# A graph attention layer: the first block of edges is gathered from x itself in the prologue

## The edit

- The source indices of block 0 are loaded first, turned by TensorE and kept; GpSimd gathers the 17 chunks of block 0 out of x, un-normalised, in the prologue. Behind the flag VectorE measures each gathered row, ScalarE normalises it, and VectorE takes its s. The gather of block 0 from the table falls away.
- `slot_free` is signalled for slot 1 as soon as the nine late dots that read it are done, for slots 2 and 3 after all.
- In the prologue GpSimd takes s of three tiles for groups 2 and 3 only; VectorE takes these for groups 0 and 1, and its order is new. The differences of the sortedness test move from GpSimd to VectorE.
- At the end some parts of the sums are cut and placed otherwise.

```diff
+    FROM_POOL = 2
-    ON_DVE = NT - ON_PE - ON_POOL
+    behind_pe = list(range(ON_POOL + ON_PE, NT))
+    dve_columns = [list(range(ON_POOL)) + behind_pe] * FROM_POOL + [behind_pe] * (NS - 1 - FROM_POOL) + [list(range(in_group[NS - 1]))]
...
+                    sp.dma_start(first_src[:], src[0:G * CH].rearrange("(g p) -> g p", p=CH)).then_inc(first_in, 16)
                     load(0)
...
+                    pool.wait_ge(first_kept, 1)
+                    for j in range(G):
+                        pool.indirect_dma_start(out=rows[:, 0, j, 0:F], **on_row(x, index[:, 0, j:j + 1])).then_inc(gathered[0], 16)
                     pool.wait_ge(line_in, 48)
-                    nc.gpsimd.tensor_tensor(rise[:, 0], line_f[:, 1:EP + 1], line_f[:, 0:EP], ALU.subtract).then_inc(rises, 1)
-                    nc.gpsimd.tensor_tensor(rise[:, 1], line_f[:, HALO:EP + HALO], line_f[:, 0:EP],
-                                            ALU.subtract).then_inc(rises, 1)
+                    cast(1)
                     pool.wait_ge(uv_bc_kept, 1)
-                    dots(0)
-                    dots(1)
-                    cast(1)
                     dots(2)
                     cast(0)
-                    for k in range(3, NS - 1):
-                        dots(k)
+                    dots(3)
...
-                    for n in range(2):
-                        nc.scalar.copy(index[:, n, :], src_all[:, G * n:G * n + G]).then_inc(index_made, 1)
+                    nc.scalar.copy(index[:, 1, :], src_all[:, G:2 * G]).then_inc(index_made, 1)
...
+                    dve.wait_ge(first_in, 16)
+                    nc.vector.tensor_copy(first_f[:], first_src[:]).then_inc(first_cast, 1)
+                    dve.wait_ge(first_turned, 1)
+                    nc.vector.tensor_copy(index[:, 0, :], turn_ps[:, NP, 0:G]).then_inc(first_kept, 1)
...
-                    spread(1, 2)
-                    roots(1, 2)
+                    spread(1, NS)
                     dve.wait_ge(uv_summed, 1)
                     nc.vector.tensor_copy(uv_col[:].rearrange("p f s -> p (f s)"), uv_ps).then_inc(uv_kept, 1)
-                    for j in range(ON_DVE):
-                        dot(0, j)
+                    for j in range(4):
+                        measure(2, j)
+                    roots(1, 2)
+                    dots(0)
+                    spread(2, 3)
+                    roots(2, 3)
                     dve.wait_ge(wt_turned, 1)
                     nc.vector.tensor_copy(WT[:].rearrange("p a f -> p (a f)"), wt_ps[:]).then_inc(wt_kept, 1)
-                    spread(2, 3)
-                    roots(2, 3)
-                    for j in range(ON_DVE):
-                        dot(1, j)
+                    dots(1)
                     spread(3, 4)
                     roots(3, 4)
                     spread(4, NS)
+                    dots(2)
+                    roots(4, NS)
                     edges()
-                    for j in range(ON_DVE):
-                        dot(2, j)
-                    roots(4, NS)
-                    for j in range(ON_DVE):
-                        dot(3, j)
-                    for j in range(in_group[4]):
-                        dot(4, j)
+                    dots(3)
+                    dots(4)
...
                     pool.sem_inc(pool_at, 1)
+                    if k.i is None and k.c == 0:
+                        return
...
                     sums(w, 0)
-                    sums(w, 1)
                     turn_top(k)
                     turn_agg(k.plus(-2))
-                    outer(k.plus(-2))
+                    sums(w, 1)
                     sums(w, 2)
                     sums(w, 3)
+                    outer(k.plus(-2))
...
                 def body():
+                    act.wait_ge(raw_var, 1)
+                    nc.scalar.activation(raw["std"], raw["var"], ACT.Sqrt).then_inc(raw_std, 1)
+                    act.wait_ge(raw_shift, 1)
+                    for j in range(G):
+                        nc.scalar.activation(rows[:, 0, j, 0:F], rows[:, 0, j, 0:F], ACT.Relu, bias=raw["shift"][:, j:j + 1],
+                                             scale=raw["rstd"][:, j:j + 1]).then_inc(raw_h, 1)
                     act.wait_ge(one_set, 1)
                     one_hots(Step(0))
...
+                    s_side = acc[:, 1, 0:F]
+                    nc.vector.tensor_copy(s_side, uv_bc[:, 0, :]).then_inc(s_side_kept, 1)
+                    in_slot_1 = sum(t < G for t in late_d)
...
+                    for n in range(in_slot_1):
+                        late(n)
+                    dve.wait_ge(d_made, in_slot_1)
+                    dve.sem_inc(slot_free, 1)
+                    dve.wait_ge(gathered[0], 16 * G)
+                    for j in range(G):
+                        nc.vector.bn_stats(raw_stats[:, j, :], rows[:, 0, j, 0:F]).then_inc(raw_measured, 1)
+                    dve.wait_ge(raw_measured, G)
...
+                    late(in_slot_1)
+                    dve.wait_ge(raw_std, 1)
...
+                    for n in range(in_slot_1 + 1, len(late_d)):
+                        late(n)
                     dve.wait_ge(d_made, len(late_d))
-                    dve.sem_inc(slot_free, UNROLL - 1)
+                    dve.sem_inc(slot_free, UNROLL - 2)
+                    dve.wait_ge(s_side_kept, 1)
+                    for j in range(G):
+                        dve.wait_ge(raw_h, j + 1)
+                        if j >= 2:
+                            dve.wait_ge(raw_s, j - 1)
+                        nc.vector.tensor_tensor_reduce(product[:, j % 2, :], rows[:, 0, j, 0:F], s_side, 1.0, 0.0,
+                                                       ALU.mult, ALU.add, rows[:, 0, j, S:S + 1]).then_inc(raw_s, 1)
+                    dve.wait_ge(raw_s, G)
```

More of the change, by code:

```diff
@@ L75, in gnn_kernel @@
     NT, GRP = 10, 5
+    NP, ON_PE, ON_POOL = 2, 4, 3
+    FROM_POOL = 2
     QN = 128
@@ L83, in gnn_kernel @@
     assert NS == 5
-    NP, ON_PE, ON_POOL = 2, 4, 3
-    ON_DVE = NT - ON_PE - ON_POOL
+    behind_pe = list(range(ON_POOL + ON_PE, NT))
+    dve_columns = [list(range(ON_POOL)) + behind_pe] * FROM_POOL + [behind_pe] * (NS - 1 - FROM_POOL) + [list(range(in_group[NS - 1]))]
+    dve_upto = [sum(len(c) for c in dve_columns[:k]) for k in range(NS + 1)]
     FULL = 128
@@ L137, in gnn_kernel @@
         assert (UNROLL - 1) * G >= TQ and FULL == QN
+        raw_stats = sb("raw_stats", [CH, G, 6], F32)
+        raw = {k: sb(f"raw_{k}", [CH, G], F32)[:] for k in (
+            "gap", "gap2", "total", "sq", "sq_all", "var", "std", "inv", "ratio", "step", "rstd", "shift")}
         wide_set = sem("wide_set")
@@ L163, in gnn_kernel @@
             iota_i = sb("iota_i", [CH, 3 * WN], I32, ctx)
+            first_src = sb("first_src", [G, CH], I32, ctx)
+            first_f = sb("first_f", [G, CH], F32, ctx)
             pad_16 = sb("pad_16", [G, CH], I16, ctx)
@@ L199, in gnn_kernel @@
             src_kept = sem("src_kept", ctx)
+            first_in = sem("first_in", ctx)
+            first_cast = sem("first_cast", ctx)
+            first_turned = sem("first_turned", ctx)
+            first_kept = sem("first_kept", ctx)
             sums_linked = sem("sums_linked", ctx)
@@ L237, in gnn_kernel @@
             line16_out = sem("line16_out", ctx)
-            rises = sem("rises", ctx)
             lows = sem("lows", ctx)
@@ L295, in _ @@
                     line_of = lambda a: a.rearrange("(p k) -> p k", p=PN)
-                    sp.wait_ge(line16_made, 1)
+                    sp.wait_ge(line16_made, 2)
                     sp.dma_start(line_of(dst16_pad[CH:CH + E]), line16[:]).then_inc(line16_out, 16)
@@ L303, in _ @@
                         sp.wait_ge(s_kept, k + 1)
-                        sp.wait_ge(dots_made, ON_DVE * (k + 1))
-                        sp.wait_ge(pool_dots, k + 1)
+                        sp.wait_ge(dots_made, dve_upto[k + 1])
+                        if k >= FROM_POOL:
+                            sp.wait_ge(pool_dots, k + 1 - FROM_POOL)
                         store(NT * k, NT * k + NT)
                     for j, upto in ((0, GRP), (GRP, in_group[NS - 1])):
-                        sp.wait_ge(dots_made, ON_DVE * (NS - 1) + upto)
+                        sp.wait_ge(dots_made, dve_upto[NS - 1] + upto)
                         store(NT * (NS - 1) + j, NT * (NS - 1) + upto)
@@ L336, in dots @@
                         pool.wait_ge(h_made, NT * k + ON_POOL)
-                        if k:
-                            pool.wait_ge(pool_dots, k)
+                        if k > FROM_POOL:
+                            pool.wait_ge(pool_dots, k - FROM_POOL)
                         t = NT * k
@@ L342, in dots @@
                         for n, half in enumerate((128, 64, 32, 16, 8, 4, 2, 1)):
-                            pool.wait_ge(pool_product, 8 * k + n + 1)
+                            pool.wait_ge(pool_product, 8 * (k - FROM_POOL) + n + 1)
```

(93 more changed lines are left out.)

## What the kernel has to compute

```python
h = jnp.maximum(_layernorm(x, axis=-1), 0.0)
z = h @ W.T
logits = z[src] @ a_src + z[dst] @ a_dst + e_feat @ a_e
e = jax.nn.leaky_relu(logits, 0.2)
m = jax.ops.segment_max(e, dst, num_segments=N)
ex = jnp.exp(e - m[dst])
denom = jax.ops.segment_sum(ex, dst, num_segments=N)
out = x + jax.ops.segment_sum((ex / denom[dst])[:, None] * z[src], dst, num_segments=N)
```

## The kernel as it stood

| | |
|---|---|
| time, median of 3 | 1121.08 us |
| profiled execution | 1119.69 us, its span 1117.9 us |
| GpSimd (POOL) busy | 816.5 us, 73% |
| TensorE (PE) busy | 868.4 us, 78% |
| VectorE (DVE) busy | 795.2 us, 71% |
| ScalarE (ACT) busy | 482.8 us, 43% |
| the chain that ended last | POOL 66%, issue 22%, PE 2%, DVE 2% |

### Profiler output for the unedited kernel

The page is one execution under the profiler, slowest core; times in us unless marked ns, Lnnn a source line. Parts: engine busy times, 40 slices in busy tenths (PEclk is TensorE's granted clock), DMA queues, the critical chain, the costliest instruction groups (busy, mean ns, idle before and its releaser), DMA issues.

```text
span 1117.9 us, 16776 instructions
## 1 busy us (share of the span) xinstructions
PE 868.4 (78%) x4809; PEld 698.0 (62%) x4809; DVE 795.2 (71%) x2543; ACT 482.8 (43%) x716; POOL 816.5 (73%) x887
## 2 busy tenths in 40 slices
PE   4505787878888888787788788788788878878777
PEld 4504666766766666666676576576666666656555
DVE  6756767866866776876786686686777677677584
ACT  5737434434533533533543443453453353354330
POOL 6377777777777777777777777777777777777771
PEclk8556899999889889899898999989889889989999
DMA  9595575576566566556557556556656656656642
GB/s 318 208 217 156 156 197 162 158 184 176 157 173 186 157 166 194 156 160 198 158 159 199 159 158 188 171 155 181 180 155 171 190 155 165 196 155 166 193 115 55
DMA packets 173401, 193.00 MB, mean 173 GB/s; under 512 B 124202, under 2 KB 138173, under 8 KB 172864
## 3 DMA queue, kind: packets, MB, share of 16 engines
q0 software_dynamic: 39888, 109.82, 35.8%
q1 hardware_dynamic: 133488, 82.88, 25.6%
HBM read 179.55 MB, written 13.09 MB: 172 GB/s over the span
## 4 chain that ended last, share of the span: by engine, by line
POOL 66%; issue 22%; PE 2%; DVE 2%; DMA 1%; ACT 0%; POOLq 0%; DVEq 0%; SPq 0%; ACTq 0%
POOL gathered_rows L955 66%; PE acc L997 2%; DVE product L1373 1%; DMA d_line<-d_all 1%; DMA d_rows<-d_line 0%; PE z_ps L1034 0%; ACT apart L1128 0%; DMA gathered_rows<-node_table,index 0%; POOLq L61 0%; POOLq L952 0%; DVE wts L1237 0%; DVE ef_a L1202 0%; DVEq L875 0%; ACT aggT L1159 0%; POOLq L833 0%
## 5 line engine op out<-in xcount | busy, mean ns | idle before, releaser
L955 POOL DMA_INDIRECT gathered_rows<-node_table,index x831 | 786.5, 946 | 266.0 <-issue 252.5
L997 PE MATMUL acc<-gathered_rows,wts 128*128 128x257 f32 x2758 | 722.3, 419 | 134.4 <-DVE wts L1237 121.7
L997 PEld LDWEIGHTS acc<-gathered_rows,wts 128*128 128x128 f32 x2758 | 564.5, 211 | 247.0 <-DVE wts L1237 130.9
L1237 DVE TENSOR_SCALAR wts<-held_ps,rel,ex 128x128 f32<-128x128 f32 x1340 | 431.6, 401 | 18.3 <-ACT ex L1139 18.2
L1128 ACT ACTIVATE apart<-dst_bc,id_now 128x2176 bf16<-128x2176 int16 x147 | 184.2, 1315 | 12.4 <-DMA dst_wide<-in_dst 9.5
L1133 ACT ACTIVATE is_dst<-apart,one_col 128x2176 bf16<-128x2176 bf16 x147 | 184.2, 1315 | 2.1
L1139 ACT ACTIVATE ex<-below 128x17 f32<-128x17 f32 x50 | 10.9, 218 | 304.8 <-DVE below L1332 262.0
L1149 ACT ACTIVATE agg<-acc,den 128x256 f32<-128x256 f32 x48 | 22.7, 473 | 241.2 <-DVE den L1250 241.2
L1267 DVE TENSOR_TENSOR r<-gathered_rows,ee 128x17 f32<-128x17 f32 (+2 forms) x50 | 9.2, 184 | 148.4 <-DMA gathered_rows<-node_table,index 148.4
L1311 DVE TENSOR_TENSOR_SCAN fwd<-cut,turn_bank 17x191 f32<-17x191 f32 x50 | 27.0, 539 | 57.1 <-PE turn_bank L1012 57.1
L1202 DVE TENSOR_TENSOR ef_a<-ef,held_ps 128x1088 f32<-128x1088 f32 x49 | 62.0, 1265 | 0.0
(11 more groups left out here) (127 smaller groups left out, 437.1 us busy)
## 6 DMA issues: line engine op xcount, KB each, us to landing
dst_bc<-dst_pad SPq DMA_DIRECT2D x49, 544.0 KB
ef<-in_edge_attr SPq DMA_DIRECT2D x48, 544.0 KB
gathered_rows<-node_table,index POOLq DMA_INDIRECT x831
x_now<-in_x SPq DMA_DIRECT2D x48, 128.0 KB
out<-o SPq DMA_DIRECT2D x48, 128.0 KB
x_all<-in_x SPq DMA_DIRECT2D x9, 640.0 KB, 9.7
node_table<-gathered_rows SPq DMA_DIRECT2D x4, 1290.0 KB
dst_wide<-in_dst SPq DMA_DIRECT2D x47, 17.0 KB
```

The costliest lines, as they stand in the source:

```text
L955: pool.indirect_dma_start(out=rows[:, s, j, :], **on_row(table, index[:, s, j:j + 1])).then_inc(done, 16)
L997: mm = nc.tensor.matmul(acc[:, w.c % 2, 0:F + 1], wts[:, n, :], rows[0:CH, chunk // G % UNROLL, chunk % G, 0:F + 1], start=(n == first), s ...
L1237: ins = nc.vector.tensor_scalar(wts[:, n, :], ids[:, at:at + WN], rel[:, h, b:b + 1], ex[:, h, b:b + 1], ALU.is_equal, ALU.mult)
```

## Timing with the edit

Run time stayed within half a per cent, up by 0.15%.

The changed kernel takes 1122.11 us (median of 20 runs, 1120.45 to 1124.42), the kernel before 1120.80 us (20 runs, 1119.33 to 1122.60): ratio 1.0015, 95% interval 1.0009 to 1.0021. It is 1.3 us slower, by little but clearly. Of the two executions whose traces are read here, that of before lay near the fast edge of its runs (1119.69 us) and that of after near the slow edge (1123.99 us); their spans, 1117.9 and 1122.3 us, differ by more than the medians do.

What follows compares the result with a forecast made beforehand. GpSimd's gathers were taken to bound the kernel; nearly all of the 21.3 us saved is given back by idling, leaving 1121.1 - 1.1 - 1.0 - 1.0 = 1118.0 us, with 1113.5 to 1122 in 8 of 10 cases.

Steps and rivals of the forecast that it cites:

- the stall: GpSimd before block 2: idles about 17 us for its index list, giving back nearly all of the 21.3 us.
- the prologue: VectorE's prologue: loses a 3.60 us wait, gains six dots (2.1 us), inputs share the DMA; 1 us gain counted.
- The later list: ScalarE's copy of block 2's index list: some 8.5 us later, at 97.8, 1.1 us ahead of 98.91.
- the 3.1 forecast: Whole kernel: three small gains, 1.1 us at block 2's start, 1.0 in the prologue, 1.0 in the tail.
- The tail: End of kernel: an outer product (1.13 us) moves behind the last sums; gain about 1 us.
- The rival that the prediction named: Prologue: early gathers delay x's loads by some 5 us more than VectorE gains, giving 1124 us; slower: 0.11.

## Looking back

### Why the prediction was right on the stall and wrong on the prologue

**Main cause of the outcome.** Seventeen gathers left GpSimd's run, which issues one each 1.25 us: 21.3 us less work on the engine that bounds the kernel. All of it came back, because GpSimd can't start block 2 before ScalarE has copied that block's index list, and ScalarE copies it only after the node terms d have been through DRAM and after it has built the masks of a step. Until now that copy was ready 9.63 us before its use and cost nothing; GpSimd, now earlier, idled 16.4 us for it. With the lists of blocks 2 and 3 copied first thing behind the flag, and nothing else changed, the kernel took 1108.12 us, 0.9905 times the kernel before.

So the time goes by when that list is there, and not by when block 1, the new first, starts: its wait for nine dots ahead of it is hidden in the 16.4 us. The copy came 10.13 us later: 8.3 us for new work put among the late dots (the dot products that VectorE takes behind the flag to complete d), 2.71 us for a prologue that ended later, less 0.89 us for a shorter way through DRAM. It had been 9.63 us ahead of its use, and the gather starts 0.96 us behind it: 10.13 - 9.63 + 0.96 = 1.46 us later at block 2's first gather (98.91 to 100.37). The measured medians moved by 1.31.

**The stall, as forecast.** The prediction said that GpSimd would idle about 17 us before block 2 and that nearly all of the 21.3 us would be given back: 16.41 us were measured. It took this from one row of the trace before: the list of block 2 was copied at 89.28 us, only 9.6 us ahead of its use, while GpSimd was about to arrive some 20 us earlier. Both ends of the stall came later than forecast, block 1 at 62.9 us instead of 59 and block 2 at 100.37 instead of 97.8, in the main for one reason, the late prologue, so the length fits better than either end.

**The later list, nearly as forecast.** 8.5 us more were counted up to the end of the late dots, for the statistics of block 0's rows and what belongs to them. The dots ended 11.01 us later (67.08 to 78.09), 2.71 of it the prologue's, so 8.3 us. The d round trip was a little shorter (11.60 us from the last dot to TensorE, 12.49 before), and the copy came at 99.41. The prediction took the copy's start for the gather's; the gather started 0.96 us behind it.

**The prologue: the step that failed.** The prediction counted a gain of 1 us: 3.6 us of wait saved on VectorE, 2.1 us of dots added, about half a microsecond for loads that share the DMA with the early gathers. Measured was a loss of 2.71 us (the path behind the flag started at 57.01 us instead of 54.30; 3.5 us by the one other trace with this prologue), so the term was off by 3.7 us and had the wrong sign. With it put right the forecast's sum is 1121.7 us instead of 1118.0, and without the tail's 1 us, judged below, 1122.7. The part that was mis-sized is the shared DMA: without the early gathers, the order else unchanged, the path started at 53.10 us, so the new order gained 1.2 us, near the 1.5 counted, and the early gathers cost 3.9 us instead of half a microsecond. The windows of the trace before, between 10 and 25 us, already showed that there was no room. Their columns: stretch, length, busy us of TensorE, its weight loads, VectorE, ScalarE and GpSimd (instructions), granted clock, DMA share, GB/s.

```profile
10.00:15.00 5.00, 3.83 (x15) 2.66 (x13) 4.09 (x15) 3.88 (x8) 4.47 (x4) 1.00 1.01 412
15.00:20.00 5.00, 1.27 (x11) 1.03 (x11) 4.69 (x26) 3.64 (x9) 4.69 (x6) 0.69 1.01 410
20.00:25.00 5.00, 5.00 (x24) 5.00 (x25) 1.40 (x7) 3.04 (x8) 4.31 (x9) 0.50 1.06 260
```

The DMA is full (share 1.01 to 1.06), so there was no room for the bytes of the early gathers; they could only push loads back. In the changed kernel, from 4 to 33 us, the queues moved (packets, MB, share of the 16 engines):

```profile
q1 hardware_dynamic: 2854, 7.85, 78.1%
q0 software_dynamic: 816, 2.23, 23.2%
```

2.23 MB at some 400 GB/s are 5.6 us, by estimate; the target list was there 6.47 us later than without the early gathers (32.76 us instead of 26.29). The Trainium skill says in its page DMA: Bandwidth & Descriptors, section "Issuing engines are not separate DMA queues", that DMAs from different engines run on the same 16 DMA engines and interleave. The trace agrees: the gathers (q0) took 23.2% of those engines, and the loads with the first stores of the table (q1) kept 78.1%.

The prediction looked for the damage at the loads of x. It fell in the main on the load behind them in the queue, the target list, which reached GpSimd's cast at 32.76 us. From there it spread by order, not by data: TensorE's turns (transposes) of that list stand in its queue ahead of the turns of group 2, ScalarE's copies wait for those, and behind them in ScalarE's queue stand the normalising of groups 2 and 3 and the roots of group 4, for which VectorE waits. The waits of the changed kernel show this way, engine by engine:

```profile
34.16 0.93 PE L431 MATMUL wt_ps<-ident,rows_f 83*128 83x83 f32 x5 [4.94 <-POOL rows_f L345]
...
36.66 0.59 ACT L476 COPY hT<-turn_ps 128x512 f32<-128x512 f32 x1 [2.77 <-PE turn_ps L409]
...
37.78 0.42 DVE L536 CUSTOM_DVE_ANT_0 junk<-gathered_rows,uv_bc_ps 128x256 f32<-128x256 f32 x1 [1.12 <-ACT gathered_rows L470]
...
40.82 0.22 DVE L616 RECIPROCAL norm_ps<-std 128x10 f32<-128x10 f32 x1 [1.15 <-ACT std L465]
```

Three runs bear out where the delay came from. Without the early gathers the kernel took 1117.78 us, 0.9978 times the kernel before, with the path at 53.10 us. With gathers of 64 bytes for an edge instead of 1,024 the path started at 53.67. With the list loaded ahead of the last group of x it started at 54.55, 2.46 us sooner than in the changed kernel. The last two kernels took 1118.43 us each, in a single run, beside 1120.12 us of the kernel before: with the prologue about as early as before, the change is a gain, if one of 1.7 us and not of the 3.1 forecast.

**The tail: smaller than forecast.** 1 us was counted for the outer product that moved. From the last gather's issue to the last output row's start it is 18.95 us in the kernel before (1094.53 to 1113.48) and 18.95 us in the changed one (1098.69 to 1117.64); in the run of the new order without early gathers it is 18.09. So 0 to 0.9 us. The row of the kernel before:

```profile
1113.48 0.48 DVE L1289 SCALAR_TENSOR_TENSOR o<-z_ps,den,x_now 128x256 f32<-128x256 f32 x1 [1.74 <-PE z_ps L1034]
```

**The range.** The upper end of 1113.5 to 1122 us left 4 us above the forecast, and the shared DMA, which had not been worked out, took 3.4 of them by itself (3.9 us instead of 0.5); 1122.11 us lies just above it. The rival that the prediction named, a slower kernel because the early gathers hold up the loads, is the one that happened, though by way of the list more than of x, and smaller than the 1124 us given for it.

**What stays open.** Why the kernel with the lists copied early gains 12 us over the kernel before and not more was not tested by a run of its own. In its trace VectorE waited 8.6 us for gathers instead of 140.4, and 176.0 us instead of 59.0 for TensorE's turn of r (the sums that the attention weights start from), so as far as waits tell its steps bind about as much as GpSimd does; but that execution took 1105.56 us, and what made the median 1108.12 was not seen. Of the early gathers' traffic, bytes and packets were not told apart.

### What to carry to other kernels

When work is taken off the engine that bounds a kernel, write down for its next instructions everything that they wait for and when each comes. Here a list with 9.6 us to spare became a wait of 16.4 us, as the engine arrived some 15 us earlier and the list came 10 us later. A small copy that needs no late data belongs at the head of its engine's queue, not behind work that waits for DRAM. And before a transfer is moved into another stage, read that stage's DMA share: where it is 1.0, divide the bytes by the GB/s in that row and ask which loads stand last in the queue and who waits behind them.

### What the runs showed of the hardware

One instruction of GpSimd hides how long its transfer runs. A gather is 0.95 us long in the trace, and its data land 2.8 us after issue (the median that the trace of the changed kernel gives). The Trainium skill's page Perfetto Trace Analysis, section "DMA Instruction — SWDGE (GPSIMD)", says that the profiled end is that of writing descriptors, not of moving data; these numbers agree.

The pace at which GpSimd issued gathers hardly moved with what the DMA did. Among 64-byte rows, 1,024-byte rows in a prologue whose DMA was full, and table rows later on, the median gather took 944 to 949 ns of GpSimd's time. The early gathers of the changed kernel and of the kernel with 64-byte rows:

```profile
L364 POOL DMA_INDIRECT gathered_rows<-in_x,index x17: 949/949/1148, 4.4 to 24.7; - x17
L364 POOL DMA_INDIRECT gathered_rows<-in_x,index x17: 940/944/1143, 4.4 to 24.6; - x17
```

What the bytes cost showed in the loads beside them: with the 1,024-byte rows the target list came 6.47 us later than without early gathers.
